# Vision tower on one core: skewed loads split in four, alternating patch tiles, embeddings of two later steps inside the first

### What is the reference?

```python
def reference(x, ...):
    # _L0_tok_ref: embedding
    patches = _patchify(x, 16)                          # (16, 49, 768)
    h = _layernorm(patches, ln1_g, ln1_b)
    h = _layernorm(jnp.einsum('bnd,ed->bne', h, W) + b, ln2_g, ln2_b)
    # _L0_attn_ref on query = _layernorm(h): 12 heads of 64, 4 groups
    q, k, v = ...                                       # grouped projections of query
    content_score = jnp.einsum('bind,bjnd->bnij', q + r_w_bias * SCALE, k)
    r_head = jnp.einsum('td,dnh->tnh', position_embeds, r_kernel)
    pos_score = jnp.einsum('bind,tnd->bnit', q + r_r_bias * SCALE, r_head)
    pos_score = rel_shift_gather(pos_score, s, shift=1) # row i is moved by i
    attn_prob = jax.nn.softmax(content_score + pos_score, axis=-1)
    attn_out = jnp.einsum('bnij,bjnd->bind', attn_prob, v).reshape(b, s, D_MODEL) @ Wo + bo
    h = h + _layernorm(query + attn_out) * gamma + beta
    # _L0_ffn_ref on x = _layernorm(h): attention and gelu MLP; the second half of
    # the images sums three narrower versions with the gumbel weights
    x = x + attn_branch(_ln(x))
    return h + x + mlp_branch(_ln(x))
```

### What does the change do?

Each skewed load becomes four transfers of 32 rows, and the waits on it count accordingly. `xT` and `emb_mm` become two tiles per lane that alternate by step, in place of `xT_first` and the single ones, so that the transposed patches of the third step (number 2) are fetched before the first scores are stored. The norm of the patches gets semaphores of its own, so that a later step's norm can run out of turn. The embedding matmuls of steps 2 and 3 are placed inside step 0. The number and the places of the filler matmuls change, the two lanes change places in many spots, and the lists of SyncE, GpSimd, ScalarE, VectorE and TensorE are in a new order. All arithmetic stays.

```diff
-        xT_first = lane_sb("xT_first", [P, KC, P])
-        xT = lane_sb("xT", [P, KC, P])
-        emb_mm = lane_sb("emb_mm", [P, D + 1])
+        xT = [lane_sb("xT_even", [P, KC, P]), lane_sb("xT_odd", [P, KC, P])]
+        emb_mm = [lane_sb("emb_mm_even", [P, D + 1]), lane_sb("emb_mm_odd", [P, D + 1])]
...
             def load_scores(m, w):
...
-                skewed = bass.AP(scratch[w].tensor, TILE - 1, [[TILE * RAW, P // TILE], [RAW - 1, TILE], [1, SHIFTED]])
-                sp.dma_start(posS[w][:, 0:SHIFTED], skewed).then_inc(pos_loaded[w], 16)
+                for t in range(TILES):
+                    skewed = bass.AP(scratch[w].tensor, t * TILE * RAW + TILE - 1, [[RAW - 1, TILE], [1, SHIFTED]])
+                    sp.dma_start(posS[w][t * TILE:(t + 1) * TILE, 0:SHIFTED], skewed).then_inc(pos_loaded[w], 16)
...
             def refill_xT(m, w):
-                sp.wait_ge(tok_mm[w], m)
-                sp.dma_start(xT[w][:], x_t[ORDER[m], w]).then_inc(xT_loaded[w], 16)
+                sp.wait_ge(tok_mm[w], m - 1)
+                load_xT(m, w)
...
             for w in lanes:
-                sp.dma_start(xT[w][:], x_t[ORDER[1], w]).then_inc(xT_loaded[w], 16)
+                load_xT(1, w)
+            for w in lanes:
+                refill_xT(2, w)
             store_scores(0, 0)
...
-            front_queries(0, 0, FRONT)
-            wrel_out()
+            front_queries(0, 1, FRONT)
...
             front_squares(1, 0)
             front_squares(1, 1)
+            small_biases()
             load_table(ACT.Exp)
             exp_scores(0, 0, 0)
+            front_embed(2, 0, C)
+            front_embed(2, 1, C)
...
             def embed_part(m, w, third):
                 if third == 0:
-                    pe.wait_ge(xT_loaded[w], 16 * m)
+                    pe.wait_ge(xT_loaded[m % 2][w], 16 * (m // 2 + 1))
                     if m == 1:
                         for i in range(PAIRS // 2):
                             pe.wait_ge(qw_ready[i], 1)
+                    elif m == 2:
+                        pe.wait_ge(emb_ready[w], 2)
                     else:
-                        pe.wait_ge(raw_ready[w][1], m)
-                front_embed(xT, w, C, range(2 * third, 2 * third + 2))
+                        pe.wait_ge(raw_ready[w][1], 2)
+                front_embed(xT[m % 2], w, C, range(2 * third, 2 * third + 2))
...
             content_scores(0, 0)
             content_scores(0, 1)
-            embed_part(1, 0, 1)
-            embed_part(1, 0, 2)
-            stay_busy(0, D3, 19)
+            embed_part(2, 1, 0)
+            embed_part(2, 0, 0)
+            embed_part(2, 0, 1)
+            embed_part(2, 0, 2)
+            embed_part(2, 1, 1)
+            embed_part(2, 1, 2)
+            stay_busy(0, D3, 7)
             transposes(0, 0, 0)
...
             front_scores(1, 1)
+            stay_busy(0, D3, 1)
+            embed_part(3, 0, 0)
+            embed_part(3, 0, 1)
+            embed_part(3, 0, 2)
             turn_norm(0, 0)
-            embed_part(2, 0, 0)
-            embed_part(2, 0, 1)
-            embed_part(2, 0, 2)
-            embed_part(2, 1, 0)
-            embed_part(2, 1, 1)
+            embed_part(3, 1, 0)
+            embed_part(3, 1, 1)
```

More of the change, by code:

```diff
@@ L29 @@
 TILE = 32
+TILES = P // TILE
 WIN = TILE + TOK - 1
@@ L268, in chunks, with var_ready, rstd_ready, norm_count @@
             return [(0, c) for c in range(0, HC, CHUNK)]
+        def var_ready(i):
+            return patch_var if i == 0 else front_var if i < FRONT_LN else back_var
+        def rstd_ready(i):
+            return patch_rstd if i == 0 else front_rstd if i < FRONT_LN else back_rstd
+        def norm_count(m, i):
+            if i == 0:
+                return m + 1
+            return (FRONT_LN - 1) * m + i if i < FRONT_LN else BACK_LN * m + i - FRONT_LN + 1
         def chunk_count(n, j):
@@ L389, in _ @@
             store(2, 0)
+            store(3, 0)
             store(3, 1)
-            store(3, 0)
             for w in lanes:
@@ L545, in _ @@
[L545 to L549, removed]
+            front_query(1, 1)
+            patch_rsqrt(2, 1)
+            patch_rsqrt(2, 0)
+            rsqrt(0, 0, 3)
+            rsqrt(2, 1, 1)
+            rsqrt(0, 1, 3)
+            query_bias(1, 1)
+            rsqrt_twice(0, 0, 4)
+            rsqrt_twice(0, 1, 4)
+            hidden_shift(1, 0)
+            once_normalised(0, 1)
+            rsqrt(2, 0, 1)
@@ L550, in _ @@
+            hidden_bias(0, 1)
+            front_h(2, 0)
+            hidden_shift(1, 1)
+            query_bias(1, 0)
             front_h(2, 1)
             rsqrt(2, 0, 2)
+            once_normalised(0, 0)
+            rsqrt(2, 1, 2)
             front_query(2, 0)
-            rsqrt(2, 1, 2)
             front_query(2, 1)
+            hidden_bias(0, 0)
+            patch_rsqrt(3, 0)
+            patch_rsqrt(3, 1)
+            rsqrt(0, 0, 5)
+            remainder(0, 0)
+            rsqrt(3, 0, 1)
@@ L555, in _ @@
             rsqrt(0, 1, 5)
             remainder(0, 1)
-            remainder(0, 0)
-            rsqrt(0, 0, 5)
+            query_bias(2, 0)
+            rsqrt(3, 1, 1)
+            rsqrt(1, 0, 3)
             query_bias(2, 1)
+            rsqrt_twice(1, 0, 4)
             rsqrt(1, 1, 3)
-            query_bias(2, 0)
+            once_normalised(1, 0)
             rsqrt_twice(1, 1, 4)
-            rsqrt(1, 0, 3)
+            hidden_bias(1, 1)
             once_normalised(1, 1)
-            rsqrt_twice(1, 0, 4)
@@ L580, in _ @@
             front_query(3, 1)
+            rsqrt(1, 0, 5)
             rsqrt(1, 1, 5)
-            rsqrt(1, 0, 5)
-            query_bias(3, 1)
             query_bias(3, 0)
+            rsqrt(2, 0, 3)
+            rsqrt_twice(2, 0, 4)
             rsqrt(2, 1, 3)
-            rsqrt(2, 0, 3)
+            once_normalised(2, 0)
             rsqrt_twice(2, 1, 4)
-            hidden_shift(3, 1)
-            rsqrt_twice(2, 0, 4)
+            hidden_shift(3, 0)
+            once_normalised(2, 1)
             remainder(1, 1)
@@ L803, in _ @@
             transposed_probs(0, 1, 0, 1)
+            front_squares(2, 0)
+            front_squares(2, 1)
+            kept_weights(0)
+            front_queries(1, 1, C)
+            front_queries(1, 0, C)
+            kept_weights(2)
             kept_weights(1)
[L805 to L808, removed]
             raw_scores(1, 0, 0)
@@ L811, in _ @@
             raw_scores(1, 1, 0)
-            n1_columns(0, 0)
-            front_embed(2, 0, C)
-            front_squares(2, 0)
+            front_embed(3, 0, C)
+            front_squares(3, 0)
+            values(0, 0, 1)
             n1_columns(0, 1)
-            front_embed(2, 1, C)
-            front_squares(2, 1)
+            front_embed(3, 1, C)
+            front_squares(3, 1)
+            second_keys(0, 1)
             second_queries(0, 1)
-            values(0, 1, 1)
-            second_keys(0, 0)
+            exp_scores(0, 0, 1)
+            values(1, 0, 0)
             exp_scores(0, 1, 1)
+            queries_out(1, 0)
             values(1, 1, 0)
-            exp_scores(0, 0, 1)
-            transposed_probs(0, 1, 1, 1)
-            values(1, 0, 0)
+            transposed_probs(0, 1, 1, 0)
             queries_out(1, 1)
-            transposed_probs(0, 0, 1, 0)
-            queries_out(1, 0)
             queries_out(1, 2)
             front_queries(2, 0, C)
+            n2_columns(0, 0)
+            front_queries(2, 1, C)
+            exp_scores(1, 0, 0)
+            raw_scores(2, 0, 0)
+            transposed_probs(1, 0, 0, 0)
             exp_scores(1, 1, 0)
             transposed_probs(1, 1, 0, 0)
[L833 to L836, removed]
+            raw_scores(2, 1, 0)
             n2_columns(0, 1)
-            n2_columns(0, 0)
-            raw_scores(2, 1, 0)
             raw_scores(2, 1, 1)
@@ L855, in _ @@
+            exp_scores(1, 0, 1)
+            second_queries(1, 1)
+            values(2, 0, 0)
+            transposed_probs(1, 0, 1, 0)
+            queries_out(2, 0)
             exp_scores(1, 1, 1)
-            exp_scores(1, 0, 1)
+            queries_out(2, 2)
             load_table(ACT.Gelu)
             gelu(0, 3)
-            transposed_probs(1, 0, 1, 0)
-            queries_out(2, 1)
-            queries_out(2, 0)
+            transposed_probs(1, 1, 1, 0)
             gelu(0, 4)
-            queries_out(2, 2)
@@ L864, in _ @@
-            gelu(0, 5)
[L865 to L869, removed]
+            load_table(ACT.Exp)
+            exp_scores(2, 0, 0)
+            front_queries(3, 0, C)
+            front_queries(3, 1, C)
+            transposed_probs(2, 0, 0, 1)
+            transposed_probs(2, 0, 0, 0)
+            raw_scores(3, 0, 0)
+            exp_scores(2, 1, 0)
+            raw_scores(3, 0, 1)
@@ L881, in _ @@
-            values(2, 0, 1)
-            gelu(1, 0)
-            second_queries(2, 0)
+            values(2, 1, 1)
+            load_table(ACT.Exp)
+            exp_scores(2, 0, 1)
```

(239 more changed lines are left out.)

376 lines of the change are left out of this document (140 added, 236 removed).

### Where does the old version spend its time?

The page is one execution under the profiler, slowest core; times in us unless marked ns, Lnnn a source line. Parts: engine busy times, 40 slices in busy tenths (PEclk is TensorE's granted clock), DMA queues, the critical chain, the costliest instruction groups (busy, mean ns, idle before and its releaser), DMA issues.

```text
span 225.5 us, 6657 instructions
## 1 busy us (share of the span) xinstructions
PE 198.5 (88%) x2784; PEld 170.0 (75%) x2784; DVE 132.4 (59%) x302; ACT 101.2 (45%) x221; POOL 93.2 (41%) x189
## 2 busy tenths in 40 slices
PE   1999999404888999989999999979999999999994
PEld 1998779404766977867988797868778878898894
DVE  2385130433486377988469778774686776368501
ACT  7112401008704646157668537434773634556221
POOL 3044000008999998402999720189002007800400
PEclk9999999955599999999999999999999999999999
DMA  6891239995102682003220000224100000100101
GB/s 229 281 260 63 86 126 225 244 247 202 68 1 92 196 214 105 29 3 159 103 88 0 3 3 3 97 80 149 60 3 3 0 3 1 38 3 0 37 1 35
DMA packets 8031, 19.95 MB, mean 88 GB/s; under 512 B 1169, under 2 KB 3106, under 8 KB 8002
## 3 DMA queue, kind: packets, MB, share of 16 engines
q1 hardware_dynamic: 7314, 19.16, 27.2%
q10 hardware_dynamic: 688, 0.38, 0.7%
HBM read 14.81 MB, written 4.72 MB: 87 GB/s over the span
## 4 chain that ended last, share of the span: by engine, by line
PE 63%; DMA 11%; DVE 9%; POOL 8%; issue 4%; ACT 2%; SPq 1%; DVEq 0%; POOLq 0%
PE ps L1596 9%; PE ps L1614 9%; DMA wo<-w_o_dram 8%; PE ps L1418 5%; PE ps L1530 5%; PE ps L1402 4%; PE ps L1369 3%; PE ps L1499 3%; PE ps L1627 3%; PE ps L1543 3%; PE ps L1383 3%; PE ps L1468 2%; PE ps L1388 2%; DVE top L1039 2%; PE ps L1623 2%
## 5 line engine op out<-in xcount | busy, mean ns | idle before, releaser
L424 POOL TENSOR_TENSOR var_eps<-mv,norm_eps 128x1 f32<-128x1 f32 x34 | 7.4, 218 | 60.3 <-DVE mv L980 60.3
L777 ACT ACTIVATE hid<-ps,col 128x196 f32<-128x196 f32 x48 | 17.7, 422 | 24.3 <-PE ps L1596 24.1
L1596 PE MATMUL ps<-n2T,w 96*128 96x196 f32 (+2 forms) x120 | 25.4, 341 | 0.0
L1369 PE MATMUL ps<-ident,prob 113*128 113x113 f32 x96 | 13.6, 284 | 12.7 <-ACT prob L672 12.5
L1623 PE MATMUL ps<-wtok 128*128 128x128 f32 x168 | 24.8, 287 | 0.0
L1092 DVE RECIPROCAL inv<-ps 96x196 f32<-96x196 f32 x16 | 22.0, 1372 | 3.4 <-PE ps L1388 3.4
L1623 PEld LDWEIGHTS ps<-wtok 128*128 128x128 f32 x168 | 22.1, 198 | 1.9 <-issue 1.4
L1369 PEld LDWEIGHTS ps<-ident,prob 113*128 113x128 f32 x96 | 10.5, 151 | 15.4 <-ACT prob L672 13.6
L1596 PEld LDWEIGHTS ps<-n2T,w 96*128 96x128 f32 (+2 forms) x120 | 19.2, 186 | 2.5 <-issue 1.1
L425 POOL TENSOR_TENSOR rstd<-var_eps,minus_half 128x1 f32<-128x1 f32 x34 | 19.8, 583 | 2.7
L1614 PE MATMUL ps<-w_kept,hid 128*113 128x64 f32 (+2 forms) x144 | 20.7, 288 | 0.0
(11 more groups left out here) (135 smaller groups left out, 412.3 us busy)
## 6 DMA issues: line engine op xcount, KB each, us to landing
raw_scores<-raw SPq DMA_DIRECT2D x8, 480.0 KB, 3.1
posS<-raw_scores SPq DMA_DIRECT2D x8, 464.5 KB
xt<-x_dram SPq DMA_DIRECT2D x8, 384.0 KB, 9.8
xT<-x_t_dram SPq DMA_DIRECT2D x6, 384.0 KB, 12.3
w<-w_fc_dram SPq DMA_DIRECT2D x2, 576.0 KB, 15.9
xT_first<-x_t_dram SPq DMA_DIRECT2D x2, 384.0 KB, 5.9
out_dram<-res SPq DMA_DIRECT2D x8, 96.0 KB, 1.8
wtok<-w_tok_dram SPq DMA_DIRECT2D x1, 576.0 KB, 3.6
```

Of the source, the lines that this page charges most:

```text
L777: last = act.activation(blocks(hid_all[:, j, i, :]), ps[w][:, bank, i * BOTH:(i + 1) * BOTH].rearrange("p (x t) -> p x t", t=TOK), ACT.Gel ...
L1369: last = pe.transpose(ps[w][:, m // 3, (m % 3) * P:(m % 3) * P + ROWS], prob[w][0:ROWS, m, :, :].rearrange("p r t -> p (r t)"), ident[0:RO ...
L1596: last = pe.matmul(dst, w1[a:b, kc, cols], blocks(n2T_all[a:b, kc, :]), start=(opened and k == 0 and not (small and i > 0)), stop=(k == le ...
```

### How long did it take before?

| | before |
|---|---|
| median of 3 runs | 225.72 us (225.71 to 226.52) |
| profiled execution, own time | 227.54 us |
| its span in the profile | 225.5 us |
| TensorE (PE) busy | 198.5 us, 88% of the span |
| VectorE (DVE) busy | 132.4 us, 59% |
| ScalarE (ACT) busy | 101.2 us, 45% |
| GpSimd (POOL) busy | 93.2 us, 41% |
| DMA moved | 19.95 MB, mean 88 GB/s |

### Faster or slower?

New time over old: 0.9397, so faster.

| | median | ratio to the kernel before, 95% interval |
|---|---|---|
| before | 226.12 us (225.71 to 227.47) | |
| after | 212.59 us (212.46 to 213.15) | 0.9397, 0.9351 to 0.9442 |

The change takes 13.5 us off; the forecast was 210 us with a range of 204 to 217 us. First the places of the earlier trace rows in the kernel after, from its timeline (start, length, engine, line, operation, tiles, count, idle before).

The account below looks back on a forecast made before the run. TensorE was taken as the bound from about 80 us, except for its first-step standstill of 12.08 us. Gains of 9 + 4.4 + 2 = 15.4 us off 225.72 gave about 210 us, range 204 to 217 us.

Parts of the forecast that it names:

- Step one: First step: four-way split loads clear the DMA backlog, second step's patches land earlier, TensorE restarts some 9 us earlier.
- the landing forecast for the patches: First step: the second step's patches, awaited by ScalarE until 51.36 us, would land near 43 us.
- The extra issues: Skewed loads in the first step: six more issues at around half a microsecond, costing about 3 us.
- Step two: Third step's embedding moves into the first step's shorter gap: 4.4 us leave the TensorE-bound part, replacing most fillers there.
- Step three: First step: TensorE kept warmer where 7.29 us of work ran partly at half clock, worth about 2 us.
- the clock term: The gain of about 2 us from keeping TensorE warmer in the first step's stretch partly at half clock.
- The rival: Skewed load slow for row pattern; extra issues delay patches 3 us, tighter orders add waits: 229 us; slower 0.04.

### Why was the prediction right, and where some of its terms were not?

**The main cause.** The kernel went from 226.12 to 212.59 us mainly because each skewed load now runs on all DMA engines and not on about four. The old load was one transfer over four groups of 32 rows. Alone in the queue it kept 0.24 to 0.29 of the 16 engines busy, at 74 to 92 GB/s, where the four transfers reached 0.78 and 229 GB/s. With only the split put into the kernel before, it took 217.00 us against 226.02 us; with only the split taken out of the kernel after, 223.89 us against 212.59 us. And with still one transfer, but its 128 rows in one run in place of four groups, the kernel before took 215.72 us and a load landed in 3.6 us (a kernel for its time only, as it reads the later groups' scores from other places). So the outer dimension was the fault, not the number of transfers and not the unaligned rows. The Trainium skill, page "DMA: Bandwidth & Descriptors", section "Why a DMA increments its semaphore by 16 and not by 1", says that a transfer runs on the largest number of engines up to 16 that divides the slowest dimension of both its patterns. By that rule four groups mean 4 engines, and 32 or 128 rows mean 16; the shares measured here agree.

**Step one, 9 us because TensorE restarts earlier in the first step: right in its number and its cause, not in its path.** Forecast was that the backlog behind the slow loads, more than the loads themselves, holds up the second step's patches and so TensorE's restart. The backlog was there: in the kernel before, the first lane's scores were ready at 43.3 us (42.51 + 0.77 us) and the patches that ScalarE squares first came only at 51.36 us; after the change they were squared at 39.56 us, and the late weight `wo` landed in 5.5 us in place of 18.0 us. The restart moved from 54.05 to 44.52 us, 9.5 us, but only for the first lane, as the second lane's transposes waited until 48.13 us; some 1.4 us went to the small biases, which the new order puts ahead of the first exponential. With the split alone the restart moved by 7.7 us and the span still fell by 9.4 us. What carried the gain on was GpSimd, which the forecast did not name: it waits for the late weights in the same queue and starts at 41.03 in place of 50.63 us with the split alone. By the profile's chain its work, and not TensorE's restart, then sets when TensorE gets `nr`, the first step's normalised rows: at 62.45 in place of 71.84 us. That the landing forecast for the patches, 43 us, was near is partly luck: its own terms, 7 us off each of two loads less 3 us for the issues, give 51.36 - 11 = 40.4 us. The extra issues cost what was estimated: 4.45 us for eight in place of 1.65 us for two.

**Step two, 4.4 us because the third step's embedding leaves the TensorE-bound part: the number came out, its reason did not.** The place that this embedding left, 72.2 to 76.6 us in the kernel before, lies ahead of the 80 us from which on the forecast itself called TensorE the bound; with the embedding gone it was bound by GpSimd, busy 3.76 of 4 us there. With the split and this embedding moved, the kernel took 222.56 us, 5.6 us more than with the split alone: TensorE waited 3.04 us and then ran 22 us at a mean granted clock of 0.53. With 18 fillers in the emptied place it took 215.78 us. With the fourth step's embedding moved in there instead, the idle place and the half clock appeared where that one had been (224.49 us), and 7 fillers in that second place gave 216.26 us. The embeddings had thus been doing two jobs, and a move took the second one, keeping TensorE at its 2.4 GHz, away from where it was needed. What the whole change gains beyond the split, 217.00 - 212.59 = 4.4 us, is the new arrangement as a whole: it needs 126 filler matmuls in place of 168, 18.6 us in place of 24.8 us, while TensorE's idle time stays about that of the split alone (18.7 against 17.6 us) and the granted clock at 1.00 from 60 us on. Nearly all of it arises behind TensorE's first matmuls on `nr`. From these to the end of the span it is 153.7 us in the kernel before and with the split alone, 153.0 us with both embeddings early under the old orders and both places filled, and 149.4 us in the kernel after, the same with its split taken out (in these two, 2.2 us of the fourth step's embedding run ahead of `nr`). Both embeddings early under the old orders thus did not give it, and that it comes to the 4.4 us forecast is luck as far as these runs show. How much of it belongs to the new orders by themselves, without the embeddings, was not tried and stays open.

**Step three, 2 us for a warmer TensorE in the first step: not found.** Less its fillers, TensorE was busy 198.5 - 24.8 = 173.7 us before and 192.7 - 18.6 = 174.1 us after, so the warmer stretch saved no TensorE work that the profiles show. Behind the waits that were left the clock still fell: with the split alone, 3.11 us of waiting ahead of the restart, the twelve transposes took 2.52 us as before, and the granted clock was 0.50 from 48 to 52 us; in the kernel after it was 0.57 in that stretch. Where the restart came without a wait, with the load as one run of 128 rows, the twelve took 1.33 us, but the clock fell to 0.50 from 52 to 60 us instead, and TensorE was busy 198.9 us in all.

**The sum.** Forecast were 9 + 4.4 + 2 = 15.4 us; found were 9.0 for the split and 4.4 for the rest, which to the rounding make the 13.5 us. The 1.9 us between the two sums are about the clock term that was not found.

**The rival, that the load is slow for its shifted rows and the extra issues make the kernel slower, at 229 us,** is refuted: the same shifted rows in one run landed in 3.6 us, and the issues cost 2.8 us on a queue whose later transfers still landed over 10 us earlier.

### What carries over to other kernels?

Look at the DMA share while a transfer runs alone: here about a quarter of 16 engines marked an outer dimension of four. What was issued behind it waited as well, so price the backlog and not only the transfer, and follow the profile's chain to see which engine passes the delay on; here it was GpSimd and not the engine with the longest wait in view. Before moving work out of a stretch, ask what else it did there: here another engine set the pace of one such place, it fell idle, and 1.3 to 3 us of idleness were followed by some 22 us at half the clock. Judge an arrangement by the fillers that it needs beside its idle time, since both are TensorE time that yields nothing.

### What did the hardware show that was not expected?

The half clock lasted although TensorE was hardly idle in it. After a wait of 3.04 us it was busy 21.82 of the next 22 us by the profile, and the granted clock was still 0.53 on average; after one of 1.33 us, 21.71 of 22 us at 0.50. Where 1.73 us of fillers stood in that second place, the clock was 1.00 throughout the same stretch, and the kernel took 216.26 us in place of 224.49 us. A wait of that size does not always do it: with the third step's embedding moved and its place filled, TensorE waited 1.28 us ahead of 44.04 us and the clock stayed at 1.00 until 52 us. What decides that such a stretch begins, and what ends it, these runs do not show.
